# Reordering the path to the first tile of a gated two-layer block: group 0 ahead, band through TensorE, constants sooner

### Which function is being tuned?

```python
def layer0_attention(queries, keys, W_reduce, b_reduce):     # band of 20
    keys_r = jnp.einsum('bkd,qd->bkq', keys, W_reduce) + b_reduce
    sims = jnp.einsum('bqd,bkd->bqk', queries, keys_r) + band_mask(S)
    return jnp.einsum('bqk,bkd->bqd', softmax(sims), keys)

x = x + tanh(g_xattn[0]) * layer0_attention(layernorm(x), ctx, ...)
xf = layernorm(x)
# two routed experts (top 1) and a shared one, each 128 -> 512 -> 128
x = x + tanh(g_ffn[0]) * (routed(xf) + shared(xf))
# layer 1
k, v = split((layernorm(ctx) * lnc_s + lnc_b) @ Wkv)
x = x + tanh(g_xattn[1]) * attention16(layernorm(x), k, v, null_kv)
x = x + tanh(g_ffn[1]) * moe16(layernorm(x))
```

### What was edited?

Group 0 is taken through scores, exponential, turn and product before group 1's rows are turned. The band is written into the scores' bank by a product of the identity and the band, on which the scores are accumulated; the maximum and the exponential read that bank, and the added copy `sm` is gone. TensorE runs turns of the identity (`wake`) before its first product and again after the gain. The row constants are loaded ahead of a weight, the small column copies (`small_parts`) move ahead of the first maximum, the context's scaling and the scaling of group 1 behind it. The keys k4 and k5 move into unit 0 of the loop, k6 and k7 into unit 1.

```diff
...
 LAG = 3
+WAKE = 16
 NEG_BIG = -100000000.0
...
-SIDE = [("lnc", 7, "act"), ("cn0", 6, "act"), ("wk0", 7, "act"), ("k0", 6, "act"), ("k1", 7, "act"),
-        ("wk1", 6, "act"), ("k2", 7, "act"), ("k3", 6, "act"), ("k4", 7, "act"), ("k5", 6, "act"),
-        ("k6", 7, "act"), ("k7", 7, "act"), ("wq0", 7, "dve"), ("wq1", 7, "dve"),
+SIDE = [("lnc", 6, "act"), ("wk0", 7, "act"), ("cn0", 6, "act"), ("k0", 7, "act"), ("k1", 6, "act"),
+        ("k2", 7, "act"), ("wk1", 6, "act"), ("k3", 7, "act"), ("k4", 6, "act"), ("k5", 7, "act"),
+        ("k6", 6, "act"), ("k7", 7, "act"), ("wq0", 7, "dve"), ("wq1", 7, "dve"),
         ("null", 7, "act"), ("wv0", 7, "dve"), ("wv1", 7, "dve"), ("v0", 7, "dve"), ("v1", 7, "act"), ("v2", 7, "dve"),
         ("v3", 7, "act"), ("v4", 7, "dve"), ("v5", 7, "act"), ("v6", 7, "dve"), ("v7", 7, "act"), ("cn1", 0, "act")]
-SIDE_AT = {u: SIDE[10 + u][0] for u in range(15)}
+SIDE_AT = {0: ["k4", "k5"], 1: ["k6", "k7"], **{u: [SIDE[10 + u][0]] for u in range(2, 15)}}
...
         xT, krT = free[0:2], free[2:4]
-        sm, p0 = ([t.rearrange("p (b n) -> p b n", b=GB) for t in free[k:k + 2]] for k in (4, 6))
+        p0 = [t.rearrange("p (b n) -> p b n", b=GB) for t in free[6:8]]
         nm0 = sb("nm0", [P, NG, GB])
...
-        NCONST, NLATE, NPREP = 7, 14, 12
+        NIDENT, NCONST, NLATE, NPREP = 3, 7, 14, 12
         LN0, LN1, LN2, LNX = 0, 2, 4, 6
...
             sp.dma_start(ctx[:, :, :], ctx_in).then_inc(ld["ctx"], 16)
+            sp.dma_start(rows[:, :], rows_in.partition_broadcast(P)).then_inc(ld["rows"], 16)
             sp.dma_start(wkT, wkT_in).then_inc(ld["wk"], 16)
-            sp.dma_start(rows[:, :], rows_in.partition_broadcast(P)).then_inc(ld["rows"], 16)
             sp.dma_start(w1raw, w1_in).then_inc(ld["w1"], 16)
...
                 put(pool.memset(first[64 * r:64 * r + 1, :], 1.0), True, late_consts)
-            power()
-            power()
-            power()
+            for _ in range(4):
+                power()
             def low(pair, whole, chunks, event):
...
+            pool.wait_ge(xh_ready, LN1 + 1)
             for n, k in enumerate((2, 0, 1)):
...
                 low(w1s, w1raw, slice(4 * k, 4 * k + 4), (w1_lo, 1))
-                if n == 0:
-                    power()
             power()
...
                     mm = pe.matmul(bank[4 + g][:, b * P:(b + 1) * P], xT[g][:, b * P:(b + 1) * P],
-                                   krT[g][:, b * P:(b + 1) * P], start=True, stop=True)
+                                   krT[g][:, b * P:(b + 1) * P], start=False, stop=True, skip_group_check=True)
                 mm.then_inc(s0_full, 1)
+            def window_band(g):
+                for b in range(GB):
+                    pe.matmul(bank[4 + g][:, b * P:(b + 1) * P], ident[:, :], band[:, :], start=(b == 0), stop=False,
+                              skip_group_check=True)
+            def wake(n):
+                for _ in range(n):
+                    pe.transpose(bank[7][:, 0:P], ident[:, :], ident[:, :])
...
+            pe.wait_ge(consts, NIDENT)
+            wake(5)
+            pe.wait_ge(consts, NCONST)
+            window_band(0)
+            wake(WAKE - 5)
             pe.wait_ge(ld["wredT"], 16)
             window_keys(0)
-            pe.wait_ge(consts, NCONST)
+            window_band(1)
             window_rows(0)
+            window_scores(0)
             window_keys(1)
-            window_scores(0)
+            context_gain()
+            wake(6)
+            window_turn(0)
+            window_values(0)
             window_rows(1)
+            turn_weights("wk", 0)
+            context_rows(0)
             window_scores(1)
-            context_gain()
-            context_rows(0)
-            window_turn(0)
-            turn_weights("wk", 0)
-            window_values(0)
             first_keys(0)
-            window_turn(1)
             first_keys(1)
-            window_values(1)
-            turn_weights("wk", 1)
             first_keys(2)
             mlp_rows(0, 0)
+            window_turn(1)
+            turn_weights("wk", 1)
             first_keys(3)
-            first_keys(4)
-            first_keys(5)
+            window_values(1)
...
                     pe.wait_ge(ld["w2"], 16)
-                    pe.wait_ge(*side_read("k5"))
+                    pe.wait_ge(*side_read("k6"))
                 if u == 12:
...
                     mlp_rows(1, 2)
-                if u in SIDE_AT:
-                    side_work(SIDE_AT[u])
+                for name in SIDE_AT.get(u, []):
+                    side_work(name)
                 if u == 17:
...
             act.wait_ge(ld["cols"], 16)
-            for g in range(NG):
+            def window_in(g):
                 act.wait_ge(kr_full, g + 1)
...
                 copy(xT[g][:, :], bank[2 + g][:, :]).then_inc(xT_sb, 1)
+            window_in(0)
             act.wait_ge(consts, NCONST)
...
                 for b in range(GB):
-                    act.activation(p0[g][:, b, :], sm[g][:, b, :], ACT.Exp, bias=nm0[:, g, b:b + 1],
+                    act.activation(p0[g][:, b, :], b4(4 + g)[:, b, :], ACT.Exp, bias=nm0[:, g, b:b + 1],
                                    accum_out=rs0[:, g, b:b + 1]).then_inc(p0_ready, 1)
...
-            window_exp(0)
-            context_gain()
             act.wait_ge(ld["rows"], 16)
             act.activation(tg[:, :], rows[:, R_G:R_G + 4], ACT.Tanh).then_inc(tanh_done, 1)
+            context_gain()
+            window_exp(0)
+            window_probs(0)
+            window_in(1)
+            weights_out("wk", 0)
             context_out(0)
-            weights_out("wk", 0)
             act.wait_ge(ld["w1"], 16)
             first_high(2)
+            keys_out(0)
+            keys_out(1)
             window_exp(1)
-            keys_out(0)
+            rows_out(0, 0)
+            keys_out(2)
             window_probs(1)
-            keys_out(1)
             weights_out("wk", 1)
-            keys_out(2)
             first_high(0)
-            rows_out(0, 0)
             keys_out(3)
             first_high(1)
-            keys_out(4)
-            keys_out(5)
...
                     rows_out(1, 2)
-                if u in SIDE_AT and (SIDE_AT[u][0] == "w" or SIDE[side_index(SIDE_AT[u])][2] == "act"):
-                    side_out(SIDE_AT[u])
+                for name in SIDE_AT.get(u, []):
+                    if name[0] == "w" or SIDE[side_index(name)][2] == "act":
+                        side_out(name)
                 if u == 5:
...
-            for g in range(NG):
-                dve.wait_ge(ld[f"x{g}"], 16)
-                spread(rows_of(g), 1.0, EPS0)
-                scaled(rows_of(g), lambda b: xh[g][:, b, :], (xh_ready, 1))
+            dve.wait_ge(ld["x0"], 16)
+            spread(rows_of(0), 1.0, EPS0)
+            scaled(rows_of(0), lambda b: xh[0][:, b, :], (xh_ready, 1))
+            dve.wait_ge(ld["x1"], 16)
+            spread(rows_of(1), 1.0, EPS0)
+            dve.wait_ge(consts, NCONST)
+            def window_max(g):
+                dve.wait_ge(s0_full, g + 1)
+                dve.tensor_reduce(nm0[:, g, :], b4(4 + g), axis=AX.X, op=ALU.max, negate=True).then_inc(sm_ready, 1)
+            def small_parts():
+                dve.wait_ge(late_consts, 2)
+                dve.wait_ge(ld["cols"], 16)
+                link(dve.tensor_tensor(b2sum[:, 0:1], cols[:, C_B2:C_B2 + 1], cols[:, C_B2 + 1:C_B2 + 2], op=ALU.add))
+                link(dve.tensor_tensor(b2sum[:, 1:2], b2sum[:, 0:1], cols[:, C_B2 + 2:C_B2 + 3], op=ALU.add))
+                dve.tensor_copy(b2wide[:, :], b2sum[:, 1:2].to_broadcast([P, P])).then_inc(prep, 1)
+                dve.tensor_copy(bs2wide[:, :], col(C_BS2).to_broadcast([P, P])).then_inc(prep, 1)
+                for r in range(2):
+                    half = slice(64 * r, 64 * r + 64)
+                    dve.tensor_copy(nvblk[half, :, :].rearrange("p c n -> p (c n)")[:, r:P:18],
+                                    cols[half, C_NV:C_NV + 1].to_broadcast([64, 8])).then_inc(prep, 1)
+                    dve.tensor_copy(nkblk[half, r:r + 1], cols[half, C_NK:C_NK + 1]).then_inc(prep, 1)
+            small_parts()
+            window_max(0)
             dve.wait_ge(ld["ctx"], 16)
             spread(ctx_of(0), 1.0, EPS1)
-            dve.wait_ge(consts, NCONST)
-            def window_max(g):
-                dve.wait_ge(s0_full, g + 1)
-                link(dve.tensor_tensor(sm[g], b4(4 + g), rep(band[:, :], GB), op=ALU.add))
-                dve.tensor_reduce(nm0[:, g, :], sm[g], axis=AX.X, op=ALU.max, negate=True).then_inc(sm_ready, 1)
-            window_max(0)
-            scaled(ctx_of(0), cn_of(0), (cn_raw, 1))
-            window_max(1)
-            dve.wait_ge(pT0_full, 1)
-            dve.tensor_copy(pT0[0], bank[0][:, :]).then_inc(pT0_sb, 1)
-            dve.wait_ge(ld["rows"], 16)
-            dve.tensor_tensor(gwd[:, :], rows[:, R_GW:R_GW + P], rows[:, R_GW + P:R_GW + 2 * P],
```

(58 more changed lines are left out.)

### What did one profiled run look like?

The page is one execution under the profiler, slowest core; times in us unless marked ns, Lnnn a source line. Parts: engine busy times, 40 slices in busy tenths (PEclk is TensorE's granted clock), DMA queues, the critical chain, the costliest instruction groups (busy, mean ns, idle before and its releaser), DMA issues.

```text
span 252.9 us, 4935 instructions
## 1 busy us (share of the span) xinstructions
PE 228.3 (90%) x1718; PEld 186.3 (74%) x1718; DVE 171.6 (68%) x486; ACT 138.3 (55%) x440; POOL 76.3 (30%) x116
## 2 busy tenths in 40 slices
PE   0877999999999989899999998899799897989995
PEld 0554488898898866678888886677688686867884
DVE  2788999436451487675777666786787797786553
ACT  2476773564483667876766767756562323623220
POOL 4123584001210037354655534243443013000000
PEclk9999999999999999999999999999979999999999
DMA  6980000000000600000000000002000000000101
GB/s 215 370 324 1 3 0 1 3 0 0 3 0 0 187 3 1 4 3 0 3 0 1 3 1 3 0 3 95 3 0 1 3 0 0 3 1 0 41 3 41
DMA packets 3084, 8.36 MB, mean 33 GB/s; under 512 B 610, under 2 KB 1012, under 8 KB 3060
## 3 DMA queue, kind: packets, MB, share of 16 engines
q1 hardware_dynamic: 2772, 7.72, 8.6%
q10 hardware_dynamic: 288, 0.33, 0.4%
HBM read 7.52 MB, written 0.52 MB: 32 GB/s over the span
## 4 chain that ended last, share of the span: by engine, by line
PE 61%; DVE 21%; ACT 8%; issue 5%; POOL 3%; DMA 1%; DVEq 0%; POOLq 0%; ACTq 0%
PE bank L656 9%; PE bank L483 8%; PE bank L485 7%; PE bank L484 7%; PE bank L737 5%; PE bank L710 4%; PE bank L701 4%; PE bank L818 3%; PE bank L724 3%; DVE stats L1223 3%; ACT ctx L1103 2%; DVE kT L1570 2%; DVE xh L1238 2%; DVE kT L1564 1%; POOL rstd L370 1%
## 5 line engine op out<-in xcount | busy, mean ns | idle before, releaser
L941 ACT ACTIVATE tiles<-bank 128x512 f32<-128x512 f32 x34 | 20.8, 612 | 25.3 <-PE bank L485 21.0
L1455 DVE COPY turned_raw<-bank 128x512 f32<-128x512 f32 x32 | 22.0, 687 | 18.1 <-PE bank L710 17.8
L370 POOL TENSOR_TENSOR rstd<-ve,mhalf 128x4 f32<-128x4 f32 x12 | 12.2, 1017 | 56.3 <-DVE ve L1228 56.3
L1115 ACT ACTIVATE kT<-bank,cols 128x512 f32<-128x512 f32 x18 | 12.4, 687 | 29.3 <-PE bank L485 29.3
L483 PE MATMUL bank<-turned,ups 128*128 128x512 f32 x60 | 28.3, 472 | 0.0
L1058 ACT ACTIVATE tiles<-bank,cols 128x512 f32<-128x512 f32 x24 | 16.5, 688 | 20.5 <-PE bank L485 20.2
L656 PE MATMUL bank<-w,tiles 128*128 128x128 f32 x192 | 25.5, 277 | 0.0
L656 PEld LDWEIGHTS bank<-w,tiles 128*128 128x128 f32 x192 | 24.3, 191 | 1.7 <-issue 0.2
L485 PE MATMUL bank<-turned,ups 128*128 128x512 f32 x60 | 23.7, 394 | 0.0
L484 PE MATMUL bank<-turned,ups 128*128 128x512 f32 x60 | 23.5, 392 | 0.0
L1103 ACT ACTIVATE tiles<-bank,nm 128x128 f32<-128x128 f32 x64 | 22.4, 378 | 0.1
(11 more groups left out here) (227 smaller groups left out, 526.8 us busy)
## 6 DMA issues: line engine op xcount, KB each, us to landing
ups_raw<-in_we SPq DMA_DIRECT2D x2, 576.0 KB, 4.7
ups_raw<-in_w SPq DMA_DIRECT2D x1, 768.0 KB, 8.8
w<-in_w SPq DMA_DIRECT2D x1, 768.0 KB, 11.2
late_raw<-in_we SPq DMA_DIRECT2D x1, 576.0 KB, 3.7
xr<-in_x SPq DMA_DIRECT2D x2, 256.0 KB, 4.0
ctx<-in_ctx SPq DMA_DIRECT2D x1, 512.0 KB, 5.7
late_raw<-in_wkT SPq DMA_DIRECT2D x1, 512.0 KB, 6.5
ups_raw<-in_wvT SPq DMA_DIRECT2D x1, 512.0 KB, 9.2
```

What stands on the lines that cost most here:

```text
L941: return act.activation(dst, src, ACT.Copy, **kw)
L1455: dve.tensor_copy(pT[s % 2][r], bank[4][:, :]).then_inc(pT_sb, 1)
```

### How fast was the old version?

| | before |
|---|---|
| median of 3 runs | 253.83 us |
| profiled execution | 254.81 us, span 252.9 us |
| TensorE busy | 228.3 us (90%) |
| VectorE busy | 171.6 us (68%) |
| ScalarE busy | 138.3 us (55%) |
| GpSimd busy | 76.3 us (30%) |
| granted TensorE clock, mean | 0.992 |

### Did it help?

Change in run time: -0.34%.

The changed kernel takes 253.05 us (median of 20, 252.16 to 254.30) against 253.78 us (median of 20, 253.66 to 254.85): ratio 0.9966, 95% interval 0.9952 to 0.9980, 0.73 us less by the medians.

A forecast was written before the change was run, and what follows sets the result against it. TensorE was taken as the limit from unit 0 on, a serial chain ahead of it. Unit 0 3.2 us sooner, less 1.9 us for keys, perhaps a few tenths back: net 1.3 to 2 us, so 252.1 us, range 250.6 to 253.4.

The forecast's parts named there:

- a small help for one product: TensorE's start: wake-up transposes should take some of the first key product's 2.04 us; the second took 1.36 us.
- The earlier maximum: Group 0's maximum on VectorE, in the serial chain ahead of unit 0, ends near 11.2 instead of 14.0 us.
- the band addition: VectorE's 0.69 us at 12.58 us, with which group 0's maximum starts, goes because TensorE puts the band into the bank.
- Unit 0 at 24.1 us: The multilayer part's first product on TensorE starts near 24.1 instead of 27.33 us, 3.2 us sooner.
- the second norm's scaling: Group 0's second norm, ahead of unit 0, no longer waits for group 1's output; scaling ends at 20.5, not 24.5 us.
- its strongest way to a loss: Group 1's exponential and bank copies, queued on ScalarE between key copies, hold unit 0 to 26.5 us; time 254.9 us.
- The keys given back, 1.9 us: Two key products go behind unit 0 into TensorE's full stretch, costing two thirds of 2.84 us, 1.9 us.
- the small column copies on VectorE and the like: Behind unit 0, a few tenths of a us may return because small column copies leave VectorE's path there.

The follow-up runs named there:

- extra turns: The changed kernel with 14 instead of 6 wake-up turns ahead of group 0's turn and 6 more behind it; 253.03 us, ratio 0.9946 against the kernel before.
- the order alone: The changed kernel without both groups of wake-up turns and with the band added by VectorE again; 256.43 us, ratio 1.0090 against the kernel before.

### Why was the prediction right in direction and too large?

**The main cause.** The kernel is faster because of two parts that work only together: the order that takes group 0 ahead, and the identity turns that keep TensorE at its higher clock level through the rests that this order puts into its work. The order without the turns and with the band added by VectorE took 256.43 us, 0.9% slower than before; the turns alone on the old order took 254.11 us, no change (ratio 1.0002); the two together, with the band still added by VectorE, took 253.12 us (ratio 0.9961), as much as the whole change (253.05 us, ratio 0.9966). With the band on TensorE and no turns the kernel was no faster either: 255.44 us, ratio 1.0032. The prediction named the order as the gain and the turns as a small help for one product. That step was wrong: the turns decide the sign. The order was run as a whole, with the sooner loads and the moved small copies in it, so what each of these gives is not shown.

**The earlier maximum: right.** The prediction let group 0's maximum end near 11.2 instead of 14.0 us; it ended at 11.16 instead of 13.99 in the profiled execution. It counted the band addition that VectorE loses as part of the gain. It shortens that step (with it the maximum ended at 11.90 us), but the time with it, 253.12 us, was the same. One thing was not foreseen: the maximum now follows the start of TensorE's first product. That was 6.10 us in this execution; in two others, with two key products put back and with extra turns, it was 6.58 and 6.91 us, and the maximum ended at 11.57 and 11.97 us. In the old order a sooner first stage was of no use, as VectorE had other work up to 12.6 us: with 24 turns ahead the scores were complete 0.92 us sooner and the maximum was not.

**Unit 0 at 24.1 us: missed.** It started at 26.35 us. From the maximum to unit 0 the prediction took 12.9 us, by way of the second norm's scaling, which it let end at 20.5 us. In the run with extra turns, in an execution that stays at the higher clock level, that way is 13.62 us: 9.43 to the end of the scaling, where 9.3 was predicted, and 4.19 behind it, where 3.6 was predicted. In that second part TensorE rests for 0.69 us until group 1's exponential is done, which waits on ScalarE behind two copies of keys: its maximum is ready at 19.75 us and the copies end at 21.40. The prediction had named this queue as its strongest way to a loss; it cost less than feared. Another order of that queue wasn't tried, so its share is read from the trace and not shown by a run. The profiled execution of the changed kernel needs 15.19 us for the way, 1.57 more: that is the price of its low clock stretch, told below.

**The keys given back, 1.9 us: too dear.** Two key products were moved behind unit 0, and the prediction subtracted 1.9 us for them from the sooner start of unit 0. As a sum this is sound, but the size was off. With the two put back ahead of unit 0 that unit starts 1.40 us later, unit 2, the third unit, stands where it stood (5.32 us behind group 1's product in both), and the kernel took 253.16 us (ratio 0.9963), the same time. Before, TensorE needed 3.37 us from unit 0 to unit 2, now it needs 4.51: 1.14 us are given back. Unit 2 is a mark behind all that was moved, so it shows the gain without such a sum. From the maximum to unit 2 it took 16.71 us before and takes 18.13 after, in two executions without a low stretch (with extra turns, and with the keys put back), so 1.42 of the lead of 2.83 us are given back even at the full clock. The largest part is TensorE's own work: group 1's turn, a weight's turn and group 1's product with the context ran ahead of the second norm before and run behind it now.

**The clock: not in the sum at all.** In 7 of the 20 executions the mean clock shows a low stretch, and they take 253.46 to 254.30 us against 252.16 to 253.11 for the others. In the profiled one TensorE is busy for 1.31 us between 12 and 15 us, falls to 1.2 GHz until 18.4 us, and the way from the maximum to unit 2 takes 19.70 instead of 18.13 us: 1.57 us. With 14 further turns in that rest, none of seven executions shows a low stretch in its mean clock; that is suggestive and, with seven, not certain.

**The sum.** At the full clock and with the maximum at 11.16 us, unit 0 would start at 11.16 + 13.62 = 24.78 us, 2.55 sooner than before, and 2.55 - 1.14 = 1.41. The prediction had 3.2 - 1.9 = 1.3. That the two come so close is luck: unit 0 was put 0.7 us too early and the keys 0.8 us too dear. Its forecast took another 0.4 us off, for the small column copies on VectorE and the like. Behind unit 2, where they stood before, nothing is gained: the rest of the execution takes 223.1 us with them there (with the turns alone) and 222.9 to 223.1 without.

So the forecast of 252.1 us was too low by 0.95 us, with the time inside its range. The 1.41 us belong to the earliest maximum; with the maximum at 11.57 and 11.97 us unit 2 started 1.00 and 0.60 us sooner than before. That agrees with the thirteen executions of mean clock 1.0, whose median is 252.61 us, 1.17 less than before, though no trace shows when each of them began. The seven with a low stretch give most or all of that gain back, and the median of all is 0.73 us less.

### What carries over to other kernels?

An order that shortens a serial chain also thins out TensorE's work at the start; price the products of that stretch at both clock levels and give the engine something to do in its rests, or the order can lose more than it gains. Measure a lead at a point behind everything that the change moved, not at the first instruction of the next stage. A test of each part alone would have thrown both of these parts away: parts that depend on each other need the run with both.

### What did the runs show of the hardware?

How long TensorE can stay at the lower level at the start was not expected: in the profiled execution of the order alone, the slowest of eight, its products took about twice their time up to about 23 us, where the same products took the short time from 6.9 us on with the most turns. The granted clock column reads 1.00 over that stretch, so at the start of a trace the level is read from the durations: 2.05 us is 1.2 GHz and 1.02 us is 2.4 GHz for the same pair of matmuls of 512 columns. For the same reason a mean clock of 1.0 doesn't vouch for the start. The Trainium skill, page "TensorE: Matmul & The Clock Gate", section "What's actually happening", says the throttled state is the default and that activity releases it; the 2.04 us of the first product before and its 1.02 us behind 24 turns agree.

Those 24 turns were all that TensorE had done before that product of 1.02 us, so turns by the identity in float32 did raise the clock here. The Trainium skill, page "TensorE: Matmul & The Clock Gate", section "Part 4: PE-mode transpose", states that a turn isn't counted as activity of the engine in the same way; here the measurement decides.

The later falls are not settled. Three profiled executions with a mean clock of 0.993 (the change, its order and turns without the band product, and the turns alone) fall to 0.50 behind a stretch between 10 and 15 us in which TensorE mostly rests. One with the same work in that stretch as the changed kernel, the one with the keys put back, did not fall.

The small column copies on VectorE, four in all, took 0.79 to 1.04 us each where they stood before, from 31.6 us on beside two fills by GpSimd, and 0.14 to 0.17 us from 9.8 us on in the new place. What slowed them wasn't tested.
